# A vision-transformer block on eight cores: the first norm's root on ScalarE from PSUM, values and queries of TensorE alternating, the projection's weights loaded and summed ahead of the queries'

## What was changed

- ScalarE loads the table of the square root behind the two squares of the tokens, with a root of a blank column, and then takes the root of the variance straight from PSUM, with the epsilon as its bias. VectorE multiplies it by 1e-6 to `s1`. The addition of the epsilon on VectorE and the power and the product on GpSimd fall away.
- The table of Gelu, loaded at the start, is loaded a second time behind the copy of `m_part`.
- On TensorE `broadcast` comes ahead of the values of tile 0, and then values 0, queries 0, values 1, queries 1, values 2. ScalarE's square of the first queries comes ahead of the values of tile 1, that of the second queries ahead of those of tile 2.
- The projection's weights are loaded third and those of the queries fourth, in the reverse of before; VectorE sums them ahead of `s1`, and its mean of them moves behind the three `k_positive`.
- Of ScalarE's splits of the early pieces, the two ahead of the keys' squares and two of the three behind the queries move to one group of four behind the values of tile 2, the fifth behind `raw_outputs(0)`. VectorE takes the total of keys' tile 2 behind the first queries.

```diff
--- before.py
+++ after.py
@@ -50,6 +50,7 @@
 
 VECS_AFTER = 1
 LOADS = [1] * 8 + [2] * 14
+LOAD_ORDER = (0, 1, 3, 2) + tuple(range(ATT_PIECES, len(LOADS)))
 PAUSE_AFTER = 10
 CONSTS_AFTER, HEADS_AFTER, ROWS_AFTER = 1, 5, 9
 ALL_ROWS = 3 * 16
@@ -130,7 +131,7 @@
 
         blank = sb("blank", [128, 1], BF16)
         mean_w = sb("mean_w", [128, 128])
-        half = sb("half", [TT, NT])
+        ln_eps = sb("ln_eps", [TT, 1])
         neg_half = sb("neg_half", [TT, NT])
         fixed = sb("fixed", [128, KT, SEQ + 1])
         fixed_c = sb("fixed_c", [128, KT, SEQ + 1])
@@ -173,7 +174,7 @@
         k_all = sb("k_all", [128, NT, KT, TI, HEADS])
 
 
-        var_e = sb("var_e", [TT, 2, NT])
+        var_e = sb("var_e", [TT, NT])
         sd = sb("sd", [TT, NT])
         r1 = sb("r1", [TT, NT])
         s1 = sb("s1", [TT, NT])
...
@@ -356,8 +356,8 @@
                     sp.dma_start(xl_raw[:, i, :], xl[:, i, :]).then_inc(ld_x[i], 16)
                 if i == VECS_AFTER:
                     sp.dma_start(vec_sb[:, :, :], vecs).then_inc(ld_vec, 16)
-            first = 0
-            for i, n in enumerate(LOADS):
+            for i in LOAD_ORDER:
+                n, first = LOADS[i], sum(LOADS[:i])
                 if first < ATT_PIECES:
                     dst = w_att[:, first:first + n, :]
                 else:
@@ -366,7 +366,6 @@
 
                     sp.wait_ge(o_ps, 2)
                 sp.dma_start(dst, w_pieces[:, first:first + n, :]).then_inc(ld_w[i], 16)
-                first += n
                 if i == CONSTS_AFTER:
                     sp.dma_start(con_sb[:, :], consts).then_inc(ld_con, 16)
                 if i == HEADS_AFTER:
@@ -479,21 +478,23 @@
             keys(1, 1)
             for k in range(KT):
                 keys(2, k)
-            values(0)
             pe.wait_ge(s1_ok, 1)
-            pe.wait_ge(var_ok, 1)
             pe.wait_ge(ld_con, 16)
             broadcast(ps_s, s1, s_ps)
-            values(1)
-            values(2)
-
-            pe.wait_ge(ld_w[load_of(W_Q)], 16)
-            for mt in range(KT):
+
+            def queries(mt):
+                pe.wait_ge(ld_w[load_of(W_Q)], 16)
                 for k in range(KT):
                     cols = slice(k * D + mt * 128, k * D + mt * 128 + 128)
                     mm = pe.matmul(ps_q[:, mt, :], w_att[:, W_Q, cols], hc_flat[:, k, :],
                                    start=(k == 0), stop=(k == KT - 1))
                 mm.then_inc(q_ps, 1)
+
+            values(0)
+            queries(0)
+            values(1)
+            queries(1)
+            values(2)
 
             def kv_product(t):
 
@@ -679,8 +680,11 @@
             for k in range(KT):
                 act.wait_ge(hc_ok, k + 1)
                 act.activation((sq[:, 0, :], ps_sq)[k], hc_flat[:, k, :], ACT.Square).then_inc(sq_ok, 1)
-            for m in EARLY[:2]:
-                split_hi(m)
+
+            act.activation(scratch[:, :], blank[:, 0:1], ACT.Sqrt)
+            act.wait_ge(pool_ready, 1)
+            act.wait_ge(var_ps, 1)
+            act.activation(sd[:, :], ps_var1, ACT.Sqrt, bias=ln_eps[:, :]).then_inc(sd_ok, 1)
 
             def k_square(t):
                 act.wait_ge(k_pos_ok, t + 1)
@@ -705,13 +709,12 @@
             act.wait_ge(s_ps, 1)
             act.activation(row_bc[:, :], ps_s, ACT.Copy).then_inc(s_ok, 1)
             values(0)
+            q_square(0)
             values(1)
-            q_square(0)
+            q_square(1)
             values(2)
-            q_square(1)
-            split_hi(EARLY[2])
-            split_hi(EARLY[3])
-            split_hi(EARLY[4])
+            for m in EARLY[:4]:
+                split_hi(m)
 
             def raw_outputs(t):
                 act.wait_ge(o_ps, t + 1)
@@ -725,6 +728,7 @@
                                    scale=w_mid[:, k:k + 1]).then_inc(c_mid, 1)
 
             raw_outputs(0)
+            split_hi(EARLY[4])
             act.wait_ge(table, 5)
             middle(0)
             raw_outputs(1)
@@ -743,6 +747,7 @@
 
             act.wait_ge(m_part_ps, 1)
             act.activation(m_part[:, :], ps_m, ACT.Copy, scale=float(D // MEAN_COLS)).then_inc(m_part_ok, 1)
+            act.activation(scratch[:, :], blank[:, 0:1], ACT.Gelu)
             split_hi(PAIR[0])
             act.wait_ge(m_ps, 1)
             act.activation(m_sb[:, :], ps_m, ACT.Identity, bias=fixed_mean[:, SEQ:SEQ + 1]).then_inc(m_ok, 1)
@@ -810,11 +815,10 @@
             dve.wait_ge(ld_w[load_of(W_PROJ)], 16)
             dve.tensor_reduce(proj_sum[:, :], w_att[:, W_PROJ, :].rearrange("p (k n) -> p k n", k=KT), AX,
                               ALU.add).then_inc(proj_sum_ok, 1)
-            dve.wait_ge(var_ps, 1)
-            dve.tensor_scalar(var_e[:, 0, :], ps_var1, LN_EPS, None, ALU.add).then_inc(var_ok, 1)
             dve.wait_ge(proj_sum_ok, 1)
-            dve.tensor_scalar(proj_mean[:, :], proj_sum[:, :], 1.0 / D, None, ALU.mult).then_inc(proj_sum_ok, 1)
             dve.tensor_scalar(proj_less[:, :], proj_sum[:, :], -1.0 / D, None, ALU.mult).then_inc(proj_sum_ok, 1)
+            dve.wait_ge(sd_ok, 1)
+            dve.tensor_scalar(s1[:, :], sd[:, :], ATT_EPS, None, ALU.mult).then_inc(s1_ok, 1)
             heads = lambda ap: ap.rearrange("p (h e) -> p h e", e=HD)
 
             def k_positive(t):
@@ -886,10 +890,15 @@
                               r1[:, :].unsqueeze(2).to_broadcast([TT, NT, TI]), ALU.mult).then_inc(mask_r_ok, 1)
             k_positive(1)
             k_positive(2)
-            for t in range(NT):
-                k_total(t)
-                k_recip(t)
+
+            dve.tensor_scalar(proj_mean[:, :], proj_sum[:, :], 1.0 / D, None, ALU.mult).then_inc(proj_sum_ok, 1)
+            k_total(0)
+            k_recip(0)
+            k_total(1)
+            k_recip(1)
             q_positive(0)
+            k_total(2)
+            k_recip(2)
             q_positive(1)
             kv_evacuate(0)
             kv_evacuate(1)
@@ -916,7 +925,7 @@
             dve.wait_ge(sq2_ok, KT)
             dve.tensor_tensor(sq[:, 0, :], ps_proj[1], sq[:, 0, :], ALU.add).then_inc(sq2_sum, 1)
             dve.wait_ge(var2_ps, 1)
-            dve.tensor_scalar(var_e[:, 1, :], ps_var2, LN_EPS, None, ALU.add).then_inc(var2_ok, 1)
+            dve.tensor_scalar(var_e[:, :], ps_var2, LN_EPS, None, ALU.add).then_inc(var2_ok, 1)
 
             def scale(m):
 
@@ -1014,7 +1023,7 @@
 
         @block.gpsimd
         def _(pool):
-            pool.memset(half[:, :], 0.5).then_inc(pool_ready, 1)
+            pool.memset(ln_eps[:, :], LN_EPS).then_inc(pool_ready, 1)
             pool.memset(neg_half[:, :], -0.5).then_inc(pool_ready, 1)
             pool.wait_ge(pool_ready, 2)
 
@@ -1039,12 +1048,8 @@
             pool.tensor_copy(fixed[:, :, SEQ:SEQ + 1], b_proj).then_inc(table, 1)
             pool.tensor_scalar(w_mid[:, :], dwc[:, :, 1], 1.0, None, ALU.add).then_inc(table, 1)
 
-            pool.wait_ge(var_ok, 1)
-            pool.tensor_tensor(sd[:, :], var_e[:, 0, :], half[:, :], ALU.pow).then_inc(sd_ok, 1)
-            pool.wait_ge(sd_ok, 1)
-            pool.tensor_scalar(s1[:, :], sd[:, :], ATT_EPS, 0.0, ALU.mult, ALU.add).then_inc(s1_ok, 1)
             by_half = w_att[:, W_PROJ, :].rearrange("p (k n) -> p k n", k=KT)
-            pool.wait_ge(proj_sum_ok, 3)
+            pool.wait_ge(proj_sum_ok, 2)
             for k in range(KT):
                 pool.tensor_scalar(by_half[:, k, :], by_half[:, k, :], 1.0, proj_less[:, k:k + 1],
                                    ALU.mult, ALU.add).then_inc(proj_c_ok, 1)
...
```

More of the change, by code:

```diff
@@ L246, in vit_block @@
         var_ps = sem("var_ps")
-        var_ok = sem("var_ok")
         sd_ok = sem("sd_ok")
@@ L1090, in _ @@
             pool.wait_ge(var2_ok, 1)
-            pool.tensor_tensor(r2[:, :], var_e[:, 1, :], neg_half[:, :], ALU.pow).then_inc(r2_ok, 1)
+            pool.tensor_tensor(r2[:, :], var_e[:, :], neg_half[:, :], ALU.pow).then_inc(r2_ok, 1)
             for m in EARLY[6:]:
```

## The computation

```python
h = concat([cls_tok, class_token, patches @ W_lin.T + b_lin]) + position      # (38, 256)
x = (h - mean(h)) / sqrt(var(h) + 1e-5)
q, k, v = split(x @ w_qkv.T)                       # 16 heads of 16
norm = lambda t: t / sum(t, -1)
q, k = (norm(norm(relu(t) + 1e-6) ** 3) for t in (q, k))
kv = k.T @ v
z = 1 / (q @ sum(k, tokens) + 1e-6)
o = (q @ kv) * z
o = o + depthwise_conv3(o) + b_dwc
h = h + o @ w_proj.T + b_proj
x = (h - mean(h)) / sqrt(var(h) + 1e-5)
g = max(softmax(rms_norm(x @ gate_w.T + gate_b) / 0.5));  g = g / (g + 1e-6)
h = h + sum over 8 experts of (gelu(x @ w1[e] + b1[e]) @ w2[e] + b2[e]) * g
```

## Where the time went without the edit

| what | us |
|---|---|
| time, median of 3 runs | 99.46 (99.42 to 99.53) |
| the profiled execution's own time | 98.7 |
| its span, slowest of 8 cores | 96.9 (96.4 to 96.9) |
| TensorE matmul busy / weight load busy | 90.8 / 80.2 |
| VectorE, ScalarE, GpSimd busy | 62.8, 53.2, 62.3 |
| granted clock of TensorE | 0.996 to 1.000 of full |
| end of ScalarE's second square of the tokens (L681) | 14.15 |
| end of the six variance products on TensorE (L410) | 15.47 |
| VectorE's sum of the projection's weights (L811) | 15.73 to 16.42, after an idle 0.85 for their load |
| VectorE's addition of the epsilon to the variance (L814) | 16.34 to 16.49 |

### Its profile

The page is one execution under the profiler, slowest core; times in us unless marked ns, Lnnn a source line. Parts: engine busy times, 40 slices in busy tenths (PEclk is TensorE's granted clock), DMA queues, the critical chain, the costliest instruction groups (busy, mean ns, idle before and its releaser), DMA issues.

```text
span 96.9 us, 1907 instructions; the slowest of 8 cores (96.4 to 96.9 us)
## 1 busy us (share of the span) xinstructions
PE 90.8 (94%) x678; PEld 80.2 (83%) x678; DVE 62.8 (65%) x167; ACT 53.2 (55%) x115; POOL 62.3 (64%) x78
## 2 busy tenths in 40 slices
PE   6988999999799999999999999999999999999960
PEld 2247758777686969998999999999999999999950
DVE  0316865687757571079899997666679958466350
ACT  6000031599647554378998488676774576557100
POOL 1003001998579964899999999999999999600000
PEclk9999999999999999999999999999999999999999
DMA  2989999994005999999950000000000000000011
GB/s 54 125 249 277 228 323 305 290 325 157 0 0 120 286 271 272 309 277 306 357 203 0 0 0 7 0 0 0 0 0 0 0 7 0 3 0 0 0 64 64
DMA packets 5265, 11.82 MB, mean 122 GB/s; under 512 B 1080, under 2 KB 1800, under 8 KB 5256
## 3 DMA queue, kind: packets, MB, share of 16 engines
q1 hardware_dynamic: 5256, 11.71, 41.6%
HBM read 11.39 MB, written 0.31 MB: 121 GB/s over the span
## 4 chain that ended last, share of the span: by engine, by line
PE 66%; DMA 9%; SPq 6%; DVE 6%; ACT 5%; POOL 3%; issue 3%; ACTq 0%; POOLq 0%
PE ps L398 27%; PE ps L599 26%; DMA w_att<-w_pieces 9%; PE ps L577 3%; PE ps L537 2%; SPq L356 2%; SPq L368 2%; ACT v_masked L694 2%; PE ps L548 2%; POOL q_cube L1070 2%; PE ps L404 1%; PE ps L445 1%; DVE ps L924 1%; POOL sd L1043 1%; DVE k_pos L822 1%
## 5 line engine op out<-in xcount | busy, mean ns | idle before, releaser
L1030 POOL TENSOR_TENSOR w_lo<-w_raw,w_hi 128x512 fp32r<-128x512 f32 x18 | 24.1, 1341 | 1.4
L757 ACT ACTIVATE g_hi<-ps,b_sb 128x304 fp32r<-128x304 f32 x32 | 16.4, 512 | 12.4 <-DVE ps L924 12.3
L924 DVE TENSOR_TENSOR ps<-ps,r_bc 128x304 f32<-128x304 f32 x32 | 15.1, 477 | 11.3 <-PE ps L599 8.9
L599 PE MATMUL ps<-x_hi,w_hi 128*128 128x304 f32 x64 | 19.7, 309 | 0.1
L398 PE MATMUL ps<-g_hi,w_hi 128*128 128x304 f32 x64 | 19.6, 307 | 0.2 <-DVE g_lo L995 0.2
L599 PE MATMUL ps<-x_lo,w_hi 128*128 128x304 f32 x64 | 19.5, 305 | 0.0
L599 PE MATMUL ps<-x_hi,w_lo 128*128 128x304 f32 x64 | 19.4, 303 | 0.0
L398 PE MATMUL ps<-g_lo,w_hi 128*128 128x304 f32 x64 | 19.3, 302 | 0.0
L398 PE MATMUL ps<-g_hi,w_lo 128*128 128x304 f32 x64 | 19.3, 301 | 0.0
L759 ACT ACTIVATE ps<-ps,b_sb 128x304 f32<-128x304 f32 x32 | 15.6, 488 | 1.0
L995 DVE TENSOR_TENSOR g_lo<-ps,g_hi 128x304 fp32r<-128x304 f32 x32 | 14.8, 464 | 1.0 <-ACT ps L759 1.0
(11 more groups left out here) (129 smaller groups left out, 127.1 us busy)
## 6 DMA issues: line engine op xcount, KB each, us to landing
w_raw<-w_pieces SPq DMA_DIRECT2D x14, 512.0 KB, 10.6
xl_raw<-xl SPq DMA_DIRECT2D x5, 272.0 KB, 6.0
w_att<-w_pieces SPq DMA_DIRECT2D x4, 256.0 KB, 8.2
w_raw<-w_pieces SPq DMA_DIRECT2D x4, 256.0 KB, 8.5
out<-out_sb SPq DMA_DIRECT2D x2, 152.0 KB, 1.8
xl_raw<-xl SPq DMA_DIRECT2D x1, 144.0 KB, 3.5
xl_raw<-xl SPq DMA_DIRECT2D x1, 128.0 KB, 2.7
con_sb<-consts SPq DMA_DIRECT2D x1, 115.0 KB, 7.8
```

Source lines behind the costliest of these rows:

```text
L599: mm = pe.matmul(ps_hid(m), w, x[:, k, :], start=(start and n == parts[0]), stop=(stop and n == parts[-1]))
L757: act.activation(g_hi[:, m % GBUF, :], ps_hid(m), ACT.Gelu, bias=b1_sb[:, m:m + 1]).then_inc(g_hi_ok, 1)
L924: dve.tensor_tensor(ps_hid(m), ps_hid(m), r_bc[:, :], ALU.mult).then_inc(u_ok, 1)
L1030: pool.tensor_tensor(w_lo[:, m, :], w_raw[:, m, :], w_hi[:, m, :].bitcast(F32), ALU.subtract).then_inc(pool_lo, 1)
```

## Timing with the edit

The edit saved 0.5% of the run time.

| | before | after |
|---|---|---|
| median, 20 runs of each in the comparison | 99.28 us | 98.71 us |
| ratio after to before | | 0.995, 95% interval 0.9929 to 0.997 |
| spans of the cores in one profiled execution | 96.4 to 96.9 us | 96.4 to 97.2 us, and core 4 with 98.2 us |

The account below looks back on a forecast made before the run. The prediction took TensorE, nearly always busy from 17.8 us, as the bound. Gains of 0.24 us before the broadcast and 0.3 us at the cube wait sum to 0.54 us, giving 98.95 us, range 98.5 to 99.4.

Parts of the forecast that it names:

- TensorE is nearly always busy from 17.8 us on: TensorE from 17.8 us: busy with full clock, so gains before the experts should reach the end almost whole.
- The root itself gates TensorE little: Norm's root on GpSimd, starting at 16.57 us behind VectorE's weight sum: said to hold TensorE little, a 0.24 us gap.
- A gap of 0.24 us ahead of the broadcast goes: TensorE between values of tile 0 and broadcast, 17.56 to 17.80 us: first gain, 0.24 us, from an earlier root.
- Of the 0.58 us of wait for the cube, 0.3 us comes back: TensorE's idle before the denominators, for GpSimd's cube of second queries: second gain, 0.3 of 0.58 us, limited by VectorE's evacuations.
- The queries ahead of the last values bring the cubes forward: TensorE's queries ahead of values of tile 2: GpSimd's cubes done near 23.3 us.
- ScalarE has room for two table loads: Two loads of 1.28 us each plus a 0.2 us dummy fit ScalarE's idle stretches of 2.4 and 2.83 us.
- The strongest risk, that copies and squares between need further loads: ScalarE: root's table lacks copies or squares, so further 1.28 us loads delay masked values and later norm; about 100.2 us.
- The splits of the weights have slack: ScalarE's split weights can come later, as GpSimd takes them only after 27 us.

Follow-up runs that it names:

- root, loads and sums without the alternation: Changed kernel with values 0, 1, 2, then both queries on TensorE, and old orders of ScalarE's squares and VectorE's totals; 0.9973 of the time before.
- the alternation without them: Kernel before with values 0, broadcast, queries 0, values 1, queries 1, values 2 on TensorE, ScalarE's squares and VectorE's totals reordered to match; 1.0005 of the time before.

## Afterwards

### Why the size was right, and its reasons only in part

**The main cause of the measured gain** of 0.50 us (ratio 0.995, 0.9929 to 0.997): the constant from the norm's root is ready earlier, and so the cube of the second queries, for which TensorE stood still before, no longer holds it. Before, the load of the projection's weights set that time by a chain with no TensorE work on it. VectorE summed those weights ahead of the epsilon in its program order, though the norm doesn't need them, and waited 0.38 to 0.85 us for their load. Behind it came GpSimd's power (0.9 us), the keys' relu, and ScalarE with squares, the root's copy, masked values and the queries' squares, then GpSimd's cube of the second queries. On all eight cores the constant from the root was ready 2.02 us after the sum began, and the cube ended 7.11 to 7.15 us after that. TensorE waited for that cube, 0.58 us on the slowest core (0.47 to 0.59 on the eight). All milestones here are counted from the first key product of the same core; the one that matters is the start of the small products that spread the inverses of the first denominators. With the load alone put ahead, and the rest of the kernel as before, it came at 12.65 us (12.70 on two cores), as in the full change, and not at 12.84 to 13.32 as before. That is shown by the traces; the time of that kernel, 0.9979 of the one before (0.9942 to 1.0016), is not clear of no gain.

The forecast was a gain of 0.54 us and a time of 98.95 us, from 99.46 (the sum by itself gives 98.92); in one comparison the kernel went from 99.28 to 98.71 us. The agreement of 0.54 with 0.50 is in part luck: one of its two terms counts for less than half in the time of the slowest core, and one step was wrong. Step by step:

- *TensorE is nearly always busy from 17.8 us on, so what it gains before the experts reaches the end almost whole.* Right for the most part. From the slowest core before to one after whose clock stayed full, 0.64 us at the first inverses was still 0.64 us at the first expert's product, and 0.50 us at the end. Where the last 0.14 us went, over more than 60 us, was not traced.
- *The root itself gates TensorE little.* This step failed. It looked only at TensorE's direct wait for the root, 0.25 us. The root also started ScalarE's queue, at the end of which TensorE waited 0.58 us. Three parts of the change were run apart: root, loads and sums without the alternation; the alternation without them; the loads alone. Each brought the inverses to 12.65 us, the first on all eight cores, the second on seven, the third on six with 12.70 on the other two. They don't add up. Each makes the second cube end at 11.0 us or earlier (10.87, 10.5 and 10.87 in the middle of the cores, 11.32 before), and anything under about that is hidden behind VectorE's evacuations, the second of which ends at 11.24 us. The core left over in the second, at 13.00 us, had a late load: there the products of keys and values began late (8.99 us against 8.84), and the third of them waited 0.24 us more for ScalarE's masked values, so that the mask of the inverses came at 12.95 us instead of 12.53.
- *A gap of 0.24 us ahead of the broadcast goes.* Right for the slowest core only, and a little small: there the products of keys and values start 0.35 us earlier (9.18 to 8.83 us). The gap is 0.25 us of it; the broadcast itself ran 0.92 us there against 0.82, for it no longer followed straight on other work. On five of the eight cores there was no such gap; their products started at 8.83 to 8.89 us before and at 8.83 after. And most of the term is lost in the time of the slowest core: the load tends to be late against the tokens where the tokens come early: the three cores with the gap had their first key product at 12.72, 12.97 and 13.25 us, and the one with the latest milestones of all had the shortest span, 96.4 us. Without the gap the slowest core would have been another one, at 96.8 instead of 96.9 us. So this term is worth about 0.1 us in that execution, an estimate, and not 0.24. With the loads alone put ahead the gap was gone on all eight.
- *Of the 0.58 us of wait for the cube, 0.3 us comes back, because VectorE follows behind.* The size was right: from the start of the keys' and values' products to the inverses it took 4.11 us before and 3.82 us after, 0.29 us less. The place was not quite: the second evacuation, for which the denominators of tile 1 wait, holds TensorE first, not the third with reciprocal and mask. With the outputs moved ahead of those denominators they started 0.55 us earlier and the inverses only 0.08 us, held by the mask. The two limits lie that close together.
- *The queries ahead of the last values bring the cubes forward.* They do (the second cube ends at 9.95 us instead of 11.62; the forecast's 23.3 us is 10.05 so counted), but this was not needed once the root or the load was earlier. Without the alternation the cube ended at 10.87 us and nothing behind the outputs was later.
- *ScalarE has room for two table loads.* Right: 1.28 us each; the root was ready 2.58 us after the first key product (16.14 us), where "near 16" on the core of before is 2.75, and before the mean ScalarE still had 1.30 us of idle, of 2.83. The Trainium skill, ScalarE: Activation LUTs, section What ACT_TABLE_LOAD costs, has about 1283 ns for the load and a drain of about 1380 ns on top. The trace agrees with the first, 1.28 us, and shows no second: the next activation starts 0.02 us behind the load (14.47 + 1.28 = 15.75, then 15.77). The measurement decides. By the Trainium skill's sum, an estimate, the root would have come 1.38 us later.
- *The strongest risk, that copies and squares between need further loads.* It didn't come: three table loads in the whole trace of a core, the one at the start and the two of the change, while squares, copies and identities ran between with the root's table in place. The Trainium skill, ScalarE: Activation LUTs, section Table sets: the hidden batching unit, says that cheap functions lie in every set; for copies and identities, which it names, this trace agrees.
- *The splits of the weights have slack.* Right: GpSimd starts on them 13.53 us after the first key product (14.16 before), and the kernels with the splits in their old place and in their new one came to the same 12.65 us.

What ScalarE's root is for shows only together with the broadcast's new place. With the root given back to GpSimd and all else as changed, the kernel took 1.002 (0.9991 to 1.0049) of the time before: TensorE could have run the broadcast at 3.44 us, as in the full change, and the constant came at 3.75, the products started at 9.29 us instead of 8.83 and the inverses at 13.10; on a core with a late load TensorE stood still for 0.95 us. With the root on ScalarE the constant comes at 2.78 to 3.10 us in the full change, and a late load is covered: with the loads in their old order the sum of the projection's weights began as late as 2.39 us and the inverses moved by only 0.07 us.

How much of the 0.50 us do the traces account for? If the tokens had come as in the profiled execution before, the latest at 13.48 us, the cores of after would have ended 83.06 to 83.17 us behind that, at 96.54 to 96.65 us, against 96.91: 0.26 to 0.37 us for cube and gap together, an estimate. That is the lower edge of the interval of 0.30 to 0.70 us. What stays open is the rest. The timed ratios of the parts (0.9973 for root, loads and sums; 1.0005 for the alternation; 0.9979 for the loads, each with an interval of 0.5 to 0.75%) are too wide to say, and all three lie above the full change's 0.995 although their milestones are the same. The full change was not timed again beside them, and what lies ahead of the first key product, which moved between 12.7 and 14.9 us among cores and executions, was not looked into.

### What to carry to other kernels

Read the chain of waits from end to end before the rows of the busiest engine: here it named a load of weights that the norm didn't need, standing ahead of the root in one engine's program order, while TensorE looked 90% busy. When several parts of a change attack one wait, ask by how much that wait must shrink before the next one takes over (here 0.3 us of 0.58), and don't add the parts. Count milestones from an event of the same core, but then go back to the span, and look at all cores: three of eight had a gap that the others lacked, and those were mostly the cores that had started early, so that closing it took little from the slowest.

### What the runs showed of the hardware

- The root of 114x3 values took GpSimd 0.89 us by its power of two tensors, and ScalarE 0.26 us straight from PSUM with the epsilon as its bias, once the table is there.
- VectorE's product of 114x3 values took 0.16 us where GpSimd was idle at its start and 0.41 us where GpSimd had begun a product of 128x256 values 0.09 us before (on core 6, where GpSimd's start was 0.02 us ahead, 0.18 us). After, on core 3 and on core 2:

```profile
16.08 0.16 DVE L821 TENSOR_SCALAR s<-sd 114x3 f32<-114x3 f32 x1
16.27 0.94 POOL L1054 TENSOR_SCALAR w_att<-w_att,proj_less 128x256 f32<-128x256 f32 x2 [8.08 <-DVE proj_less L819]
...
16.08 0.94 POOL L1054 TENSOR_SCALAR w_att<-w_att,proj_less 128x256 f32<-128x256 f32 x2 [8.44 <-DVE proj_less L819]
```

  Here it cost nothing, for TensorE came to the broadcast later; where such a value is waited for, the difference of 0.25 us is an estimate of what the order on GpSimd could give. The same two durations stand on many cores of several traces; the order was not tried apart.
- TensorE's granted clock fell for a while, near 29 to 34 us, on one or two cores in three of the profiled kernels (the changed one, that with the loads' order undone, and that with the outputs first). On core 4 of the changed one it was 0.51 of full in the mean from 29.5 to 33 us, the lower level of 1.2 GHz for nearly all of it, and 1.00 on core 3, whose TensorE had done the same work just before: both were busy for all of the 3.30 us from 26.0 to 29.3. The core with the dip ended about 1.5 us later (84.63 against 83.08 us after the first key product).
